# Reading back the even accumulator whole, and adding both accumulators on VectorE

### Which function is being tuned?

```python
xe = xn[idx]                                   # 8 experts x 256 tokens x 128
hmid = gelu(einsum('ech,efh->ecf', xe, fc1_w) + fc1_b[:, None, :])
ye = einsum('ecf,ehf->ech', hmid, fc2_w) + fc2_b[:, None, :]
weighted = (ye * gates[..., None]).reshape(-1, h)
out = zeros((T, h)).at[flat_idx].add(weighted)
gate_sums = zeros((T, 1)).at[flat_idx].add(gates.reshape(-1, 1))
out = out / maximum(gate_sums, 1e-09)
...
x = x + 0.5 * ffn(layernorm(x))
x = x + attn(layernorm(x))
x = x + 0.5 * ffn(layernorm(x))
```

### What does the change do?

SyncE reads all four batches of the even accumulator once that one is complete, and all four of the odd one once that is. VectorE adds the even sums of all four batches into `xres` first, and then the odd sums batch by batch. GpSimd no longer adds anything at the end of the stage.

```diff
                 sp.wait_ge(f["acc0"], acc_done(EXPERTS // 2))
-                read_back(0, 0)
-                read_back(0, 1)
+                for b in range(BATCHES):
+                    read_back(0, b)
 
                 sp.wait_ge(f["acc1"], acc_done(EXPERTS // 2))
-                read_back(1, 0)
-                read_back(1, 1)
-                for b in (2, 3):
-                    read_back(0, b)
+                for b in range(BATCHES):
                     read_back(1, b)
...
                 for e in range(EXPERTS):
                     scatter(f, k, e)
-
-                for b in (2, 3):
-                    tiles = slice(b * TPB, (b + 1) * TPB)
-                    pool.wait_ge(f[f"back0_{b}"], 16)
-                    pool.wait_ge(f[f"back1_{b}"], 16)
-                    nc.gpsimd.tensor_tensor(acc_sb[:, 1, tiles, :], acc_sb[:, 0, tiles, :], acc_sb[:, 1, tiles, :],
-                                            ALU.add).then_inc(f["summed"], 1)
...
             def residual_ahead(k):
 
-                for b in range(2):
+                for b in range(BATCHES):
                     dve.wait_ge(ffn[k][f"back0_{b}"], 16)
                     chain.mark(add_gated(b, 0))
 
             def residual(k, b):
                 f = ffn[k]
-                if b < 2:
-                    dve.wait_ge(f[f"back1_{b}"], 16)
-
-                    chain.wait()
-                else:
-                    dve.wait_ge(f["summed"], b - 1)
+                dve.wait_ge(f[f"back1_{b}"], 16)
+
+                chain.wait()
                 add_gated(b, 1).then_inc(f["res"], 1)
                 dve.wait_ge(f["res"], b + 1)
```

More of the change, by code:

```diff
@@ L286, in build @@
             "acc1": "Pool: the same of odd experts",
-            "summed": "Pool: even and odd experts' sums of a batch are added",
             "res": "DVE: a batch of the residual stream is complete",
```

### Where does the old version spend its time?

The page is one execution under the profiler, slowest core; times in us unless marked ns, Lnnn a source line. Parts: engine busy times, 40 slices in busy tenths (PEclk is TensorE's granted clock), DMA queues, the critical chain, the costliest instruction groups (busy, mean ns, idle before and its releaser), DMA issues.

```text
span 357.0 us, 5471 instructions
## 1 busy us (share of the span) xinstructions
PE 224.7 (63%) x1760; PEld 172.1 (48%) x1760; DVE 215.4 (60%) x786; ACT 163.7 (46%) x367; POOL 98.6 (28%) x91
## 2 busy tenths in 40 slices
PE   0960033999400789999999999986820219997000
PEld 0860032899300436666666666655710207997000
DVE  5747774234217917888888888899457761333053
ACT  2644412444200487887778887724544133342000
POOL 2245006778852000000000000000000047788802
PEclk9999999999855599999999999996555556999555
DMA  6999201234456000000000000000210002244484
GB/s 188 360 310 400 87 3 39 57 45 37 38 88 176 1 2 0 2 2 2 2 0 2 2 2 0 2 3 0 76 50 0 1 23 57 47 39 37 36 221 141
DMA packets 26663, 22.97 MB, mean 64 GB/s; under 512 B 3088, under 2 KB 24336, under 8 KB 26128
## 3 DMA queue, kind: packets, MB, share of 16 engines
q1 hardware_dynamic: 20432, 14.14, 12.8%
q0 software_dynamic: 6208, 8.52, 12.4%
HBM read 13.09 MB, written 9.57 MB: 63 GB/s over the span
## 4 chain that ended last, share of the span: by engine, by line
PE 37%; POOL 19%; DVE 18%; issue 11%; ACT 7%; DMA 5%; SPq 0%; DVEq 0%; POOLq 0%
POOL acc L446 11%; POOL taken L434 8%; PE quad L1089 6%; PE bank L1145 5%; PE quad L1128 5%; PE pair L1128 5%; ACT signs L519 4%; PE quad L1092 4%; PE pair L971 3%; PE bank L961 2%; DMA acc<-y_gated,token_i 2%; DMA acc_sb<-acc 2%; DVE stats L624 2%; DVE xres L833 2%; PE pair L1113 2%
## 5 line engine op out<-in xcount | busy, mean ns | idle before, releaser
L434 POOL DMA_INDIRECT taken<-rows,token_i x32 | 30.6, 957 | 205.9 <-DVE token_i L793 196.7
L446 POOL DMA_INDIRECT acc<-y_gated,token_i x32 | 50.0, 1562 | 9.8 <-issue 9.8
L543 ACT ACTIVATE hidden<-quad,weights 128x256 f32<-128x256 f32 x64 | 26.8, 470 | 42.9 <-PE quad L1041 42.6
L1041 PE MATMUL quad<-taken_t,weights 128*128 128x256 f32 x128 | 35.2, 424 | 1.6 <-DVE taken_t L804 1.6
L961 PE MATMUL bank<-cf,normed 128*128 128x128 f32 x48 | 11.0, 400 | 39.4 <-DVE normed L655 39.3
L833 DVE SCALAR_TENSOR_TENSOR xres<-acc_sb,gate_sum,xres 128x128 f32<-128x128 f32 x48 | 14.5, 367 | 29.1 <-DMA acc_sb<-acc 26.6
L1055 PEld LDWEIGHTS pair<-weights,hidden 128*128 128x128 f32 x256 | 30.8, 192 | 0.7
L1055 PE MATMUL pair<-weights,hidden 128*128 128x128 f32 x256 | 30.8, 275 | 0.0
L812 DVE TENSOR_TENSOR y_sum<-pair,fc_bias 128x256 f32<-128x256 f32 x16 | 6.8, 424 | 38.2 <-PE pair L1055 38.2
L1041 PEld LDWEIGHTS quad<-taken_t,weights 128*128 128x128 f32 x128 | 26.0, 214 | 6.7 <-DVE taken_t L804 3.2
L474 ACT ACTIVATE normed<-xres,shift_by,newton 128x128 f32<-128x128 f32 x24 | 9.9, 482 | 40.7 <-DVE shift_by L648 40.7
(11 more groups left out here) (153 smaller groups left out, 475.8 us busy)
## 6 DMA issues: line engine op xcount, KB each, us to landing
weights<-in_blob SPq DMA_DIRECT2D x8, 514.0 KB, 8.6
acc<-acc_sb POOLq DMA_DIRECT2D x4, 1024.0 KB, 8.1
acc_sb<-acc SPq DMA_DIRECT2D x16, 256.0 KB, 3.9
rows<-normed SPq DMA_DIRECT2D x4, 544.0 KB, 3.9
xres<-in_x SPq DMA_DIRECT2D x4, 256.0 KB, 3.6
out<-xres SPq DMA_DIRECT2D x4, 256.0 KB, 3.1
fc_bias<-in_fc_b SPq DMA_DIRECT2D x1, 512.0 KB, 6.0
taken<-rows,token_i POOLq DMA_INDIRECT x32, 2.6
```

Of the source, the lines that this page charges most:

```text
L434: nc.gpsimd.indirect_dma_start(out=taken[:, e, c, :], out_offset=None, in_=rows_dram[k], in_offset=bass.IndirectOffsetOnAxis(ap=token_i[:, ...
L446: nc.gpsimd.indirect_dma_start(out=acc_dram[k][e % 2], out_offset=bass.IndirectOffsetOnAxis(ap=token_i[:, n:n + 1], axis=0), in_=y_gated[: ...
L543: ins = nc.scalar.activation(hidden[:, e % 2, ft, :], quad[:, 2 * (e % 2) + half, t * CAP:(t + 1) * CAP], ACT.Gelu, bias=weights[:, e, FF ...
L1041: ins = nc.tensor.matmul(quad[:, 2 * (e % 2) + ft // 2, (ft % 2) * CAP:(ft % 2 + 1) * CAP], weights[:, e, ft * P:(ft + 1) * P], taken_t[:, ...
```

### How long did it take before?

| | |
|---|---|
| time, median of three | 360.43 us |
| time of the profiled execution | 358.79 us |
| its span | 357.0 us |
| VectorE busy | 215.4 us (60%) |
| GpSimd busy | 98.6 us (28%) |
| TensorE busy | 224.7 us (63%) |
| readback of accumulators | 16 transfers of 256 KB, median 3.9 us to landing |
| additions into `xres` on VectorE (L833) | 48, mean 367 ns |

### Did it help?

New time over old: 0.9906, so faster.

The changed kernel takes 357.0 us (median of six runs, 356.4 to 358.25) against 360.39 us for the kernel before (359.63 to 361.55): ratio 0.9906, interval 0.9884 to 0.9929, so 3.4 us faster, just under 1%, with 2.6 to 4.2 us inside the interval. The profiled execution took 356.4 us with a span of 354.6 us. The profiled execution of before, with a span of 357.0 us, was among the quickest of its kernel, so the two traces show 2.4 of the 3.4 us.

A forecast was written before the change was run, and what follows sets the result against it. Each expert stage's end was taken as bound by the last odd scatter, its landing, readback and additions. 360.4 - 2.5 (last stage) - 0.2 (first) gives 357.7; with some landing delay 357.9 us, range 356.9 to 359.3.

The forecast's parts named there:

- some delay of the landings: Both stages' ends: later landings were allowed for by raising the forecast from 357.7 to 357.9 us.
- the last store keeps its length: End of the last stage: the end comes 2.5 us earlier with the additions, the last store taking as long as before.
- an unchanged landing: Last stage: the last scatter lands 3.86 us after issue, at 342.11 us; additions end near 350.2 to 350.5 us.
- the way to the other side: Both stages: two additional even reads delay odd landing and reads some 2 us, giving 361.5 us; chance of slower 0.03.
- Two batches more ahead of the landing: Last stage: two batches, 2.2 us, join the additions ahead; VectorE begins them at 341.13 us.
- four reads instead of six behind it: Last stage: four reads remain behind the odd landing; odd batches, needed about 1.15 us apart, should just keep up.
- no longer stretch: Last stage: eight additions, 3.37 us beside the second GpSimd sum, take 2.19 to 2.31 us without it.
- the added work filling VectorE's idle time: First stage: 2.2 us of added additions fill 1.49 us of idle time and push the rest by 0.7 us.
- the shorter Newton step: First stage: the step that took 1.11 us beside a GpSimd sum returns to 0.17, giving 0.9 us back.

### Why was the prediction right, and where its sum was not?

The forecast was 357.9 us (356.9 to 359.3), faster. 357.0 us came, 3.4 us faster than before. The direction was right, and the time lies near the lower end of the range. The sum behind the forecast was a gain of 2.7 us, 2.5 of it in the last stage, and 0.2 us of it were given back for some delay of the landings. In the last stage the sum holds two misses of opposite sign: 1.3 us of gain that it left out and 1.0 us of loss. Together with 2.5 us they make the 2.8 us by which the last stage is shorter in the traces (18.75 us from the issue of the last scatter to the end before, 15.92 after). That it came so near is in part luck. The other 0.6 us of the measured 3.4 are not placed; single executions of one kernel lie up to some 2 us apart.

**The main cause.** GpSimd's sums over the last two batches stood on the path to the end of the kernel twice: VectorE waited for them before its last additions, and behind the second stood GpSimd's closing drain, which its sequencer has to finish before the program can end. With VectorE making all additions in the last stage alone, and the reads in their old order, the kernel took 357.63 us, 0.6% less. The new order of the reads, likewise in the last stage alone, gave 0.14%. Both together there gave 0.85% (356.41 us), as much as the change in both stages (0.94%, intervals overlapping). The gain lies in the last stage, and the largest part comes with taking GpSimd out of it. In the traces that part is nearly all drain: with the additions alone moved, VectorE's last addition ended 14.54 us after the issue of the last scatter instead of 14.71, while the stretch behind it fell from 4.04 to 2.72 us. Only with the new order of the reads as well did the additions end earlier, after 12.71 us.

**A step that failed: "the last store keeps its length".** The prediction let the end follow the last addition at the same distance as before. From the last addition to the end it took 4.04 us before and 2.75 us after. The last store needed 2.3 us to land in both, but before the change the engines then waited 1.5 us longer for GpSimd, whose drain ended 5.7 us after its last sum. The prediction read those microseconds as part of the store. With one memset of 0.1 us given to GpSimd after the last addition the changed kernel took 360.52 us, level with the kernel before (ratio 1.0008), and the end came 5.98 us after the additions. So 1.3 us of the gain is the drain, at which the sum put nothing.

**A step that failed: an unchanged landing.** The prediction let the last scatter land 3.86 us after its issue and the first odd batch come 2.8 us later. It gave 0.2 us for a delay by the early reads, and otherwise named it only as the way to the other side: some 2 us later in both stages, with 0.5 us of gain left in the last stage and 1.5 us lost in the first. (Its 361.5 us for that is 361.4 by its own terms.) The delay is real: with four even batches being read while the scatter was on its way it took 5.72 us in the last stage and 5.14 in the first; with two, and VectorE again making all additions, 4.08 us in both. So the additions ended 13.17 us after the scatter's issue where the prediction's times make 350.4 - 338.25 = 12.15 us. That it cost 1 us and not the 1.9 of the longer landing is due to the even additions, which VectorE did meanwhile; in the first stage it cost nothing that can be measured. The Trainium skill, page "DMA: Bandwidth & Descriptors", section "Queues, rings and completion order", says that a DMA engine alternates between its queues by whole packets; that fits the longer landing here, while no run shows the packets' order.

**What held.** Two batches more ahead of the landing, and four reads instead of six behind it, did let VectorE add the four odd batches almost without a gap (4.67 us for 16 additions). Additions also no longer stretch: four took 2.93 us beside GpSimd's sums in the kernel with the reads alone changed, and 1.14 us otherwise. The Trainium skill, page "SBUF — State Buffer", section "Who interferes with whom", says that a VectorE instruction with two SBUF inputs contends with a GpSimd instruction that reads SBUF. The traces agree for these additions, and for a step of 128x8 elements with two inputs, which took 1.11 us beside a sum and 0.17 alone.

**The first stage: right in size, and why it is nearly nothing.** 0.2 us less was forecast. The change in both stages and in the last alone give the same ratio (0.9906 and 0.9915), so the first stage is worth nothing that can be measured. That is a balance of two parts that each lose: with the additions alone in both stages the kernel took 359.85 us (ratio 0.9999), though the same edit in the last stage alone gave 357.63 (0.9942); with the reads alone 361.91 (1.0073) against 359.46 (0.9986). With the additions alone, two more batches of them stood behind the landing and kept TensorE without work for 4.18 us; its work then began 1.84 us later than before, at a granted clock of 0.60 and 0.54 of 2.4 GHz, near the 1.2 GHz level, for some 4 us. How much of the loss each of the two makes was not separated. The reads alone left VectorE idle 3.14 us until the later landing and put both sums onto its additions. With both parts together VectorE was idle for 0.78 us there, so the added work fills most of the longer wait. The prediction had the added work filling VectorE's idle time, and the shorter Newton step, but no later landing, so its size was right in part by luck.

What stays open: with the reads alone changed in the last stage, that stage is 0.6 us longer than before in its single trace (19.38 against 18.75 us), while the medians have it 0.5 us shorter; the spread between executions of one kernel is about 1 to 2 us, and the traces are one execution each. How the delay of the landing varies with the number of reads between two and four was not tried.

### What carries over to other kernels?

At the end of a kernel, look at which engine the others wait for after the last store has landed: a GpSimd instruction there costs its own time and the drain behind it, 5.7 us here, so by these numbers the last work of GpSimd should end that much before the last store lands. Reads started ahead of a transfer that the path waits for delay it; they pay when the engine behind has work to fill the wait, and lose when it has not. Where two edits share a stage, try each alone before giving the credit to one: here each lost 2 to 3 us in the first stage and the pair lost nothing that could be measured.

### What did the runs show of the hardware that was not expected?

- GpSimd's closing drain ended 5.7 us after a sum of 1.26 us (kernel before) and 5.7 us after a memset of 0.1 us, so its length did not follow that of the instruction before it. Where GpSimd did nothing after its last scatter, the drain ended 5.7 to 7.0 us after that instruction (four kernels).
- A scatter of 128 rows of 512 B took 3.8 to 4.1 us from issue to landing with two reads of 256 KB ahead, and 5.1 to 5.8 us with four.
- A VectorE step with a single input, 128x8 elements, took 1.24 us where it takes 0.17 us otherwise, in the kernel with both parts in the last stage alone. Its timeline of the first stage shows it beside a GpSimd sum that began 0.05 us earlier, and the two end at 115.85 and 115.88 us:

```profile
114.59 1.26 POOL L467 TENSOR_TENSOR acc_sb<-acc_sb 128x512 f32<-128x512 f32 x1 [0.18 <-DMA acc_sb<-acc]
114.64 1.24 DVE L640 TENSOR_SCALAR newton<-mv 128x8 f32<-128x8 f32 x1
```
